# Filling and skipping every gather unit, a new load order, and the closing sums on GpSimd in a recommender kernel

**Trace summary.** The page is one execution under the profiler, slowest core; times in us unless marked ns, Lnnn a source line. Parts: engine busy times, 40 slices in busy tenths (PEclk is TensorE's granted clock), DMA queues, the critical chain, the costliest instruction groups (busy, mean ns, idle before and its releaser), DMA issues.

```text
span 63.1 us, 1388 instructions
## 1 busy us (share of the span) xinstructions
PE 55.5 (88%) x501; PEld 49.5 (79%) x501; DVE 36.3 (58%) x119; ACT 33.1 (52%) x67; POOL 33.1 (52%) x38
## 2 busy tenths in 40 slices
PE   0979935979998999999999999999999999999610
PEld 0865914978796879997998899799979988997500
DVE  2426411636932591499737946892696479368670
ACT  0614905748567737576972893589077238600400
POOL 4075088887788867888666858884866000000000
PEclk9999999999999999999999999999999999999999
DMA  0595220100011000000000000100000000000000
GB/s 0 107 322 115 58 81 8 28 17 13 7 24 22 10 9 9 11 21 10 20 12 12 15 12 4 23 22 19 10 15 9 11 0 10 0 0 0 0 0 5
DMA packets 3530, 1.69 MB, mean 27 GB/s; under 512 B 2282, under 2 KB 3374, under 8 KB 3523
## 3 DMA queue, kind: packets, MB, share of 16 engines
q0 software_dynamic: 1536, 0.77, 5.7%
q1 hardware_dynamic: 1298, 0.42, 2.6%
q10 hardware_dynamic: 688, 0.40, 2.4%
HBM read 5.01 MB, written 0.01 MB: 80 GB/s over the span
## 4 chain that ended last, share of the span: by engine, by line
PE 68%; DMA 11%; DVE 8%; ACT 5%; issue 3%; POOL 2%
PE h1p L411 13%; PE h1p L405 12%; PE h1p L406 11%; PE tp L389 10%; DMA x<-L_rec_user_emb,row_ids 8%; PE dot_bank L440 6%; PE h_bank L458 4%; PE h_bank L423 4%; PE row_bank L448 3%; ACT xT_hi L200 3%; PE h_bank L424 3%; PE h_bank L426 3%; DMA ids<-r_user 3%; POOL x L179 2%; DVE h_lo L306 2%
## 5 line engine op out<-in xcount | busy, mean ns | idle before, releaser
L183 POOL DMA_INDIRECT x<-L_rec_item_emb,row_ids x16 | 16.2, 1015 | 6.7 <-issue 4.3
L405 PE MATMUL h1p<-xT_hi,w_hi 128*128 128x256 f32 x64 | 17.1, 289 | 1.0 <-ACT xT_hi L200 1.0
L183 POOL DMA_INDIRECT x<-L_rec_user_emb,row_ids x14 | 14.1, 1004 | 5.8 <-issue 3.4
L406 PE MATMUL h1p<-xT_hi,w_lo 128*128 128x256 f32 x64 | 16.6, 282 | 0.0
L200 ACT ACTIVATE xT_hi<-tp 128x512 fp32r<-128x512 f32 x16 | 9.0, 597 | 12.8 <-PE tp L389 12.8
L274 DVE TENSOR_TENSOR xT_lo<-tp,xT_hi 128x512 fp32r<-128x512 f32 x16 | 10.6, 686 | 8.0 <-ACT xT_hi L200 7.8
L411 PE MATMUL h1p<-xT_lo,w_hi 128*128 128x256 f32 x64 | 13.3, 289 | 0.0
L303 DVE TENSOR_SCALAR h_hi<-h1p,neg_b 128x256 fp32r<-128x256 f32 x16 | 7.7, 482 | 9.5 <-PE h1p L411 9.5
L405 PEld LDWEIGHTS h1p<-xT_hi,w_hi 128*128 128x128 f32 x64 | 12.1, 189 | 1.4 <-issue 0.9
L406 PEld LDWEIGHTS h1p<-xT_hi,w_lo 128*128 128x128 f32 x64 | 12.1, 190 | 0.0
L204 ACT ACTIVATE xT<-tp 128x512 f32<-128x512 f32 x16 | 9.6, 600 | 4.8 <-DVE xT_lo L274 4.8
(11 more groups left out here) (51 smaller groups left out, 55.1 us busy)
## 6 DMA issues: line engine op xcount, KB each, us to landing
w<-L_rec_dW ACTq DMA_DIRECT2D x1, 256.0 KB, 2.9
w<-L_rec_dW SPq DMA_DIRECT2D x1, 256.0 KB, 3.5
x<-L_rec_user_emb,row_ids POOLq DMA_INDIRECT x16, 2.5
x<-L_rec_item_emb,row_ids POOLq DMA_INDIRECT x16, 2.5
w<-L_rec_dW ACTq DMA_DIRECT2D x1, 128.0 KB, 3.5
b_rows<-L_rec_db SPq DMA_DIRECT2D x1, 64.0 KB, 4.3
vec_rows<-L_rec_cw SPq DMA_DIRECT2D x2, 2.0 KB
w<-L_rec_dW SPq DMA_DIRECT2D x1, 32.0 KB, 2.1
```

Source lines behind the costliest of these rows:

```text
L183: pool.indirect_dma_start(out=x[:, k, s, :], out_offset=None, in_=TABLES[table], in_offset=offset, bounds_check=TABLES[table].shape[0] - 2 ...
L405: mm(out, w1_hi[:, wc, cols], xT_hi[:, k, c, :], start=(wc == 0), stop=False)
L406: mm(out, w1_lo[:, wc, cols], xT_hi[:, k, c, :], start=False, stop=False)
```

**Timings so far.**

| | before |
|---|---|
| median of 3 executions | 66.93 us (65.28 to 67.4) |
| profiled execution, its own time | 64.85 us |
| its span in the profile | 63.1 us |
| PE, DVE, ACT, POOL busy | 88%, 58%, 52%, 52% |
| chain that ended last | PE 68%, DMA 11%, DVE 8%, ACT 5%, issue 3%, POOL 2% |
| gather, issue to landing, median | 2.5 us |
| PE waiting for ACT's `xT_hi` | 1.0 us in 3 waits, longest 0.3 us |

**Computes.**

```python
B, D = 2048, 512                      # 16 tiles of 128 rows
ue, ie = user_emb[user], item_emb[item]          # tables 62500 x 256 and 12500 x 256, f32
x0 = jnp.concatenate([ue, ie], axis=-1)
x1 = x0 * (x0 @ cw1)[:, None] + x0
x2 = x0 * (x1 @ cw2)[:, None] + x1
h = relu(x0 @ dW1 + db1)              # 512 -> 256
h = relu(h @ dW2 + db2)               # 256 -> 128
h = relu(h @ dW3 + db3)               # 128 -> 64
out = concatenate([x2, h]) @ Wo + bo
```

**Modification.**

- Unit 0 is filled too, and all 32 gathers skip the rows that would read the last row. A unit's gathers wait for its fill.
- The end rows get a semaphore each and are requested first (user) on the SP queue and second (item) on the ACT queue; the user ids move to the ACT queue, the item ids to SP.
- PE spreads each end row to its own PSUM bank; ACT fills units 0 and 1 straight from these banks, and DVE, not ACT, keeps them in `end_rows`.
- In the loop, turning the dots into rows and layer 3 of block b-2 precede the dots of block b-1. On ACT, for blocks 1 and 2, `xT_hi` of the item unit precedes the keeping of dots and h2; fills move one unit later.
- At the end, the dots of the last block follow the first half of its layer 2, and rows and layer 3 of the block before move behind the second half. The last two `parts` copies move from DVE to ACT. The cross sums move from DVE to Pool in five instructions instead of four; one addition makes all 16 score columns, in place of two.

```diff
-            sp.dma_start(ids[:, 0, :], user_ids...).then_inc(ids_landed[0], 16)
-            for table in (1, 0):
-                sp.dma_start(end_row[:, table, :], TABLES[table][last:last + 1, :]).then_inc(end_row_landed, 16)
+            sp.dma_start(end_row[:, 0, :], TABLES[0][last:last + 1, :]).then_inc(end_row_landed[0], 16)
+            sp.dma_start(ids[:, 1, :], item_ids...).then_inc(ids_landed[1], 16)
...
-                    if k == 0:
-                        pool.indirect_dma_start(out=x[:, k, s, :], ..., in_offset=offset)
-                    else:
-                        pool.wait_ge(filled, k)
-                        pool.indirect_dma_start(..., bounds_check=TABLES[table].shape[0] - 2, oob_is_err=False)
+                    pool.wait_ge(filled, k + 2 if k else s + 1)
+                    pool.indirect_dma_start(..., bounds_check=TABLES[table].shape[0] - 2, oob_is_err=False)
+            pool.wait_ge(parts_ready, BLOCKS)
+            nc.gpsimd.tensor_tensor(both[:, :, :], of_tile[:, :, 0, :], of_tile[:, :, 1, :], ALU.add)
+            nc.gpsimd.tensor_scalar(plus1[:, :, :], both[:, :, 0:2], 1.0, None, ALU.add)
+            nc.gpsimd.tensor_tensor(cross2[:, :], plus1[:, :, 1], both[:, :, 2], ALU.mult)
+            nc.gpsimd.tensor_tensor(cross[:, :], plus1[:, :, 0], cross2[:, :], ALU.mult)
+            nc.gpsimd.tensor_scalar(base[:, :], cross[:, :], bo_all[:, 0:1], None, ALU.add)
...  # ACT
-            act.dma_start(ids[:, 1, :], item_ids...)
+            act.dma_start(ids[:, 0, :], user_ids...)
+            act.dma_start(end_row[:, 1, :], TABLES[1][last:last + 1, :]).then_inc(end_row_landed[1], 16)
...
-            nc.scalar.activation(end_rows[:, :, :], endp[:, :], ACT.Copy).then_inc(end_kept, 1)
-            act.wait_ge(end_kept, 1)
-            fill(1)
+            for s in range(S):
+                nc.scalar.activation(x[:, 0, s, :], tp[0][:, 0:HALF], ACT.Copy).then_inc(filled, 1)
+            act.wait_ge(end_spread, 2)
+            nc.scalar.activation(x[:, 1, :, :], tp[1][:, 0:HALF]...to_broadcast([P, S, HALF]), ACT.Copy).then_inc(filled, 1)
...
                 if b < TOGETHER:
                     whole_of(2 * b)
+                    hi_of(2 * b + 1)
                     keep_dots(b - 1)
-                    fill(2 * b + 4)
                     keep_h2(b - 1)
-                    hi_of(2 * b + 1)
+                    fill(2 * b + 5)
...
             keep_dots(LAST)
+            keep_parts(LAST - 1)
             keep_h2(LAST)
+            keep_parts(LAST)
...  # DVE, before the rounding of w1
+            for table in range(2):
+                dve.wait_ge(filled, 2 + table)
+                nc.vector.tensor_copy(end_rows[:, table, :], tp[table][:, 0:HALF]).then_inc(end_kept, 1)
...  # DVE, the end
-            keep_parts(LAST - 1)
             add_b3(LAST - 1)
             deep_scores(LAST - 1)
-            keep_parts(LAST)
-            ...  both, cross2, cross, base, score[:, 0:S * LAST]
             add_b3(LAST)
             deep_scores(LAST)
-            nc.vector.tensor_tensor(score[:, S * LAST:TILES], ...)
+            dve.wait_ge(base_ready, 1)
+            nc.vector.tensor_tensor(score[:, :], base[:, :], deep[:, :], ALU.add)
...  # PE
-            keep_warm(3)
-            spread_end_rows()
-            keep_warm(5)
+            keep_warm(2)
+            for table in range(2):
+                spread_end_row(table)
+            keep_warm(4)
...
-                dot_products(b - 1)
                 if b >= 2:
                     dots_to_rows(b - 2)
                     layer3(b - 2)
+                dot_products(b - 1)
...
-            dots_to_rows(LAST - 1)
-            layer3(LAST - 1)
             layer2_part(LAST, 0)
             dot_products(LAST)
             layer2_part(LAST, 1)
+            dots_to_rows(LAST - 1)
             dots_to_rows(LAST)
+            layer3(LAST - 1)
             layer3(LAST)
```

More of the change, by code:

```diff
@@ L108, in recommender @@
         both = sb("both", [P, TILES, 4])
+        plus1 = sb("plus1", [P, TILES, 2])
         cross2 = sb("cross2", [P, TILES])
@@ L118, in recommender @@
         foldp = h3_bank[:, 256:257]
-        endp = tp[1]
         ids_landed = [sem("user_ids_landed"), sem("item_ids_landed")]
-        end_row_landed, vec_landed = sem("end_row_landed"), sem("vec_landed")
+        end_row_landed = [sem("user_end_row_landed"), sem("item_end_row_landed")]
+        vec_landed = sem("vec_landed")
         w1_landed = [sem("w1_user_landed"), sem("w1_item_landed")]
@@ L137, in recommender @@
         dots_done, dots_ready, dotsT_done, parts_ready = sem("dots_done"), sem("dots_ready"), sem("dotsT_done"), sem("parts_ready")
-        both_ready, cross2_ready, cross_ready = sem("both_ready"), sem("cross2_ready"), sem("cross_ready")
+        both_ready, plus1_ready, cross2_ready, cross_ready = sem("both_ready"), sem("plus1_ready"), sem("cross2_ready"), sem("cross_ready")
         base_ready, score_ready, stored = sem("base_ready"), sem("score_ready"), sem("stored")
@@ L144, in _ @@
         def _(sp):
-            sp.dma_start(ids[:, 0, :], user_ids.rearrange("(p t) -> p t", t=TILES)).then_inc(ids_landed[0], 16)
-            for table in (1, 0):
-                last = TABLES[table].shape[0] - 1
-                sp.dma_start(end_row[:, table, :], TABLES[table][last:last + 1, :]).then_inc(end_row_landed, 16)
+            last = TABLES[0].shape[0] - 1
+            sp.dma_start(end_row[:, 0, :], TABLES[0][last:last + 1, :]).then_inc(end_row_landed[0], 16)
+            sp.dma_start(ids[:, 1, :], item_ids.rearrange("(p t) -> p t", t=TILES)).then_inc(ids_landed[1], 16)
             sp.dma_start(w1[:, 0:CH, :], dW1[0:HALF, :].rearrange("(c p) n -> p c n", p=P)).then_inc(w1_landed[0], 16)
@@ L160, in _ @@
             sp.dma_start(bo_all[:, :], bo.rearrange("(a n) -> a n", a=1).to_broadcast([P, 1])).then_inc(bo_landed, 16)
-            sp.wait_ge(score_ready, 2)
+            sp.wait_ge(score_ready, 1)
             sp.dma_start(scores.rearrange("(p t) -> p t", t=TILES), score[:, :]).then_inc(stored, 16)
@@ L176, in _ @@
                     t = (k // 2) * S + s
-                    offset = bass.IndirectOffsetOnAxis(ap=row_ids[:, table, t:t + 1], axis=0)
-                    if k == 0:
-                        pool.indirect_dma_start(out=x[:, k, s, :], out_offset=None, in_=TABLES[table],
-                                                in_offset=offset).then_inc(x_landed[k][s], 16)
-                    else:
-                        pool.wait_ge(filled, k)
-                        pool.indirect_dma_start(out=x[:, k, s, :], out_offset=None, in_=TABLES[table], in_offset=offset,
-                                                bounds_check=TABLES[table].shape[0] - 2, oob_is_err=False).then_inc(x_landed[k][s], 16)
+                    pool.wait_ge(filled, k + 2 if k else s + 1)
@@ new lines, in _ @@
+                    pool.indirect_dma_start(
+                        out=x[:, k, s, :], out_offset=None, in_=TABLES[table],
+                        in_offset=bass.IndirectOffsetOnAxis(ap=row_ids[:, table, t:t + 1], axis=0),
+                        bounds_check=TABLES[table].shape[0] - 2, oob_is_err=False).then_inc(x_landed[k][s], 16)
+            pool.wait_ge(parts_ready, BLOCKS)
+            of_tile = parts[:, :, :, :, :].rearrange("p b s h i -> p (b s) h i")
+            nc.gpsimd.tensor_tensor(both[:, :, :], of_tile[:, :, 0, :], of_tile[:, :, 1, :], ALU.add).then_inc(both_ready, 1)
@@ new lines, in _ @@
+            pool.wait_ge(both_ready, 1)
+            nc.gpsimd.tensor_scalar(plus1[:, :, :], both[:, :, 0:2], 1.0, None, ALU.add).then_inc(plus1_ready, 1)
+            pool.wait_ge(plus1_ready, 1)
+            nc.gpsimd.tensor_tensor(cross2[:, :], plus1[:, :, 1], both[:, :, 2], ALU.mult).then_inc(cross2_ready, 1)
+            pool.wait_ge(cross2_ready, 1)
+            nc.gpsimd.tensor_tensor(cross[:, :], plus1[:, :, 0], cross2[:, :], ALU.mult).then_inc(cross_ready, 1)
+            pool.wait_ge(cross_ready, 1)
@@ L186, in _ @@
+            pool.wait_ge(bo_landed, 16)
+            nc.gpsimd.tensor_scalar(base[:, :], cross[:, :], bo_all[:, 0:1], None, ALU.add).then_inc(base_ready, 1)
         @block.scalar
         def _(act):
-            act.dma_start(ids[:, 1, :], item_ids.rearrange("(p t) -> p t", t=TILES)).then_inc(ids_landed[1], 16)
+            act.dma_start(ids[:, 0, :], user_ids.rearrange("(p t) -> p t", t=TILES)).then_inc(ids_landed[0], 16)
+            last = TABLES[1].shape[0] - 1
+            act.dma_start(end_row[:, 1, :], TABLES[1][last:last + 1, :]).then_inc(end_row_landed[1], 16)
@@ L194, in fill @@
                 if k < UNITS:
+                    if k == 2:
+                        act.wait_ge(end_kept, 2)
                     nc.scalar.activation(x[:, k, :, :], end_rows[:, k % 2:k % 2 + 1, :].to_broadcast([P, S, HALF]),
@@ L218, in keep_h2, with keep_parts @@
                 nc.scalar.activation(h2[:, b % 2, :], h2p, ACT.Relu, bias=b2_folded[:, 0:1]).then_inc(h2_ready, 1)
```

(39 more changed lines are left out.)

**Predicted.** TensorE's chain from 10.98 to about 57 us was taken to bound the kernel, nearly unchanged. Start 0.7 us and loop 0.3 us won, end 0.3 us lost: net 0.7 us off, forecast 66.0 us, range 64.7 to 67.1 us.

**After the run.** The kernel now needs 1.6% more time.

Over 20 executions each, the changed kernel took 66.53 us in the median (65.86 to 67.41) and the kernel before 66.71 us (65.0 to 68.2). The ratio is 1.0156, 95% interval 1.0099 to 1.0212: it compares the fast executions of both, and of the kernel before these are five of twenty, at 65.0 to 65.95 us, where the changed kernel has thirteen, at 65.86 to 66.83 us. The medians differ by 0.2 us the other way. Its profiled execution took 66.08 us with a span of 64.2 us, where the kernel before had 64.85 us (less than any of its twenty) and 63.1 us.

The account below looks back on a forecast made before the run.

Parts of the forecast that it names:

- The start: Before the first layer 1 matmul: skipping gathers take the 2.5 us median, second lands at 8.6 to 9.3 us; 0.7 us won.
- The fill on the path: Unit 0's gathers now wait for a fill: first half filled by 4.35 us, second gather requested at 6.1 to 6.8 us.
- The loop: ScalarE's new order removes part of TensorE's 1.0 us of waits for the rounded halves: 0.3 us won.
- The last stretch: At the end, Pool's sums finish near 61.4 us, behind the scores that ended at 61.05 us: 0.3 us lost.
- Pool's five sums: Closing dependent cross sums on Pool, about 0.2 us each with 0.24 us between, ending near 61.4 us.
- layer 3 of the last block: At the end it waits until the block before is read from the shared bank; addition stays at about 60.32 us.

**Why the prediction was wrong.**

The main cause: the new start returned nothing and the new end lost more than forecast, while the loop won more than forecast. In the two profiles the start lost 1.27 us, where 0.7 us were to be won: the skipping gathers of unit 0 took 4.6 and 3.2 us and not the 2.5 us of the median, and with three broadcast loads beside them held back they took 2.5 us each. The end lost 0.97 us, of which 0.67 us is Pool's closing drain of 3.09 us, and the loop won 1.14 us (kernel before with the new loop order alone: ratio 0.983). The forecast was 0.7 us less; the profiled span grew by 1.1 us and the measured ratio was 1.0156. That the median of 66.53 us lies within the forecast range, around 66.0 us, is luck: three terms that were wrong by 0.7 to 2 us each partly cancelled.

- **The start, forecast 0.7 us won, came out 1.27 us lost. This is the step that failed.** The prediction saw that the second, whole gather of unit 0 took 5.01 us where a gather takes 2.5 us in the median, took the whole rows for the reason, and gave the skipping gathers the median. What it left out is what else was on the DMA engines. In the changed kernel three broadcast loads requested at 4.1 to 5.1 us needed 4.5 to 4.9 us each in the same stretch, and with those held back the skipping gathers took 2.5 us each; on the same chip, with the loads as they were and the end of before, they took 5.5 and 4.2 us. The whole rows are not cleared by this: in the kernel before, with the same loads held, the second whole gather fell from 5.0 to 3.6 us and not to 2.5 us, and whether the rest lies in the rows or in the earlier request is open. With w3 held as well, and all four until unit 3 had landed, the kernel before fell to ratio 0.958. A median over 32 gathers says nothing about the two at the start. The Trainium skill, in "DMA: Bandwidth & Descriptors", section "Issuing engines are not separate DMA queues", says that DMAs of scalar, sync and gpsimd run on the same 16 DMA engines and interleave; the traces agree: holding loads of SP's queue brought the first gather of Pool's queue to 2.5 us. The rows that told of the loads stand among the DMA issues of the kernel before, where bo_all, 0.5 KB, took as long to land as woh_rows (last column, us):

```profile
w<-L_rec_dW SPq DMA_DIRECT2D x1, 32.0 KB, 2.1
woh_rows<-L_rec_Wo SPq DMA_DIRECT2D x1, 32.0 KB, 4.6
...
bo_all<-L_rec_bo SPq DMA_DIRECT2D x1, 0.5 KB, 4.6
```

- **The fill on the path.** Its times were nearly right: the first half was filled at 4.34 us (forecast 4.35) and the second request came at 6.87 us (6.1 to 6.8). So the second gather was requested 2.16 us later than before and, beside the same loads, unit 0 had landed 0.2 to 0.35 us later, and both halves were turned together instead of one ahead.
- **The clock was overlooked.** In the changed kernel TensorE was idle for 3.33 us before unit 0 was turned, and the products of layer 1 then followed each other at 0.21 us, the lower level of 1.2 GHz, until about 13.1 us, and at 0.12 us after that. Ten calls of filler in place of the four just ahead of unit 0 brought 0.12 us from the first product on and shortened the two stages of the start by 0.77 us together. The change takes two of ten calls away, but that is not shown to be the reason: the kernel before with the new loop order alone has all ten and started layer 1 at 0.21 us, and so did the kernel before with the late loads held, where TensorE waited nowhere between 3.81 us and the first product. What decides the level is open. The page's clock column has 1.00 all through these stretches; the durations tell more there. The Trainium skill, "TensorE: Matmul & The Clock Gate", "Part 1: The HAM clock gate", says that the throttled state is the default and activity releases it; the run with ten calls in place of four agrees, while in the one with the loads held the work from 3.81 us on had not brought the higher level before 11.6 us.
- **The loop, forecast 0.3 us won, was 1.14 us.** The mechanism, ScalarE's rounded half coming sooner, was right and the size was not: it was read from the idle time of TensorE in the profile. In block 1 that shows 0.28 us, but the products that wait for the rounded half start 0.45 us late and those that wait for the remainder another 0.34 us, because modelled ends of matmuls cover part of a gap. The distance between the same two instructions in a block with the stall and in one without it is the better measure. That makes 0.79 us; the same stall in block 2 makes 0.28 us more.
- **The last stretch, forecast 0.3 us lost, was 0.30 us**, but by another chain than the sum had, so the agreement is luck. Pool's five sums (0.22 to 0.33 us each, forecast about 0.2) ended at 61.26 us, before the last partial score at 61.43 us, and cost nothing there; it was layer 3 of the last block, held until the block before had been read from the shared bank, which the prediction had taken as neutral.
- **The drain was not in the sum: 0.67 us.** Pool's closing drain was over at 51.2 us in the kernel before. Now Pool's program ends with arithmetic, and the drain behind it ends at 63.96 us, after SP, which waits for the store, is done at 63.3 us. With one more Pool instruction behind the last score, whose result nobody reads, the kernel before showed the same drain of 3.09 us, and this drain ended 1.5 us after SP was done. With the old end under the new start and loop both losses of the end were gone, and the ratio was 0.983.
- **How much the start loses depends on the execution.** In the one profile of the kernel before that the 1.27 us are read from, unit 0 had landed at 9.72 us and the products were at the higher level. On the chip of later runs the same start landed at 11.2 us and ran at the lower level, the new start alone had ratio 1.004 there, and the whole change 1.002: it did not win there either. Why the gathers were slower there is open.

**What to carry to other kernels.**

Before a slow transfer is put down to its own form, look at what else is in flight: if a load of half a kilobyte beside it takes as long, hold the loads that are needed late and measure again. That is a cheap trial (here ratio 0.958 for one line). An engine that was long idle at the end can make the end later by its closing drain when the last bit of arithmetic is moved to it. A stall of a pipelined engine is measured by the distance of two starts, not by its idle time.

**What the runs showed of the hardware that was not expected.**

- Pool's closing drain behind arithmetic took 3.09 us in each of the profiles with Pool arithmetic at the end (3087 to 3093 ns), and the span ended about 0.2 us after the last drain in them and in the kernel before.
- In the kernel before, a load of 0.5 KB took 4.6 us to land when it followed two broadcast loads of short rows (64 and 32 KB), where 32 KB of w3, requested just ahead of these, took 2.1 us.
- In the changed kernel with three broadcast loads held, a gather of 128 rows took 5.1 us beside them although the DMA engines were busy for only 16% of their time in that stretch (9.4 to 14.6 us).
- In the changed kernel the first skipping gather started 0.99 us after the fill that it waited for, later ones 0.3 us after the gather before.
